# Four layers of gated cross-attention and routed experts on one core: attention and routing in 256-token chunks with scores in 32-row strips

## The chip, the cores and the metric

One core of a Trainium2 chip runs the whole program. The time is the device time of one execution in microseconds (us), from the first to the last instruction and what lies around them. TensorE is the matrix engine (PE in the profile, PEld its weight loads), VectorE is DVE, ScalarE is ACT, GpSimd is POOL, and SyncE (SP) issues most of the DMAs.

## What is computed

The input x has 4 sequences of 512 tokens with 128 features; each sequence has a context of 32 keys and an integer mask over the keys. Four layers follow one another. Each adds a gated cross-attention and then a gated mixture of experts to x:

```
for l in range(4):
    x = x + tanh(g_xattn[l]) * xattn_l(norm(x), ctx)    # 16 heads of 8 (layers 0, 1, 2); one head of 128 (layer 3)
    x = x + tanh(g_ffn[l]) * moe_l(norm(x))             # 8 experts, top 2 (layers 0, 1, 2) or top 1 (layer 3)
```

The layers differ. Layer 1's attention normalises the normalised tokens again, layer 0's router reads a second normalisation, layer 2's attention takes the mask, layer 1 has a capacity of 256 rows for each expert and choice. Layer 0 has one shared expert that all tokens pass, layer 2 has two; layers 1 and 3 have none. Every layer needs all tokens routed before its experts can run over rows gathered by expert, and all results back before the next layer's tokens are complete.

## The kernel before

x stays on chip as 16 tiles of 128 tokens. Each layer has two phases.

**Attention and routing.** Tiles go in 4 groups of 4 (one sequence each). For a group, `stats` and `root` make mean and 1/sqrt (VectorE and POOL), `scale_tokens` (L912) normalises, `transpose_tokens` (L609) and `queries` (L616) make the queries of 512 tokens. For each tile, `tile` then does: scores of all 16 heads as one product of 512 columns against `kblk`, in which each head's keys stand in that head's rows and zeros elsewhere (L651; layer 2's mask is added at L654); VectorE takes the maximum over each head's keys (L1178) and subtracts it (L1192); ScalarE takes the exponential (L965); TensorE transposes the 512 probabilities in four blocks (L628), ScalarE copies them out (L962), TensorE multiplies with `vblk`, values plus a column of ones for the sums (L664); VectorE divides (L1173, L1184); TensorE transposes (L672), projects (L636) and adds the bias (L639); VectorE adds into x (L1166). Four tiles later the group is routed: statistics, scaling into `pay`, transposes (L706; in layer 0 a second normalisation and L713), logits (L726, bias L730), the top two (L1224, L1227), ranks within each expert (L748 and L746), row numbers (L1245 to L1251), and POOL scatters the rows of 128 tokens by indirect DMA to a table in device memory (L523), eight for each group with top 2.

**Experts.** After the last group VectorE makes tables of which expert and rows each tile of the expert loop takes (`tables`), SyncE zeroes the padding (L374) and loads row tiles (L389). The loop (`experts`) transposes a row tile (L816), multiplies with the expert's weights (L827), applies the nonlinearity, multiplies again (L839), and POOL scatters the rows to `result` (L553). Layers 0 to 3 have 39, 32, 39 and 23 such tiles. Then SyncE loads `result` into `pay` (L413), 256 KB for each group and choice, and `combine` (L1430) adds the weighted rows into x at the head of the next layer.

The shared experts (`shared`: L788, L790, L801) are cut into parts, 3 for each group in layer 0 and 5 in layer 2. Parts begin at step 20 or 24 of the walk, and `rest_of_parts` runs all that remain ahead of the expert loop; in both layers all of them come before it.

**What sets the order.** Each engine runs its own program in a fixed order, and semaphores tie them. In the attention phase `walk` counts steps, one tile each; the table `AT` says at which distance behind a group's first tile each piece comes, and every engine walks the same steps. Banks of the accumulator memory are given to purposes by hand. At the start POOL makes all constants (L431 to L474) before VectorE and TensorE begin, and layer 0's context and its normalised copy are made together.

## Time and profile before

| | us |
|---|---|
| median of 3 runs | 871.07 |
| lowest and highest | 863.84, 880.53 |
| the profiled execution | 869.64 |
| its span, first to last instruction | 867.9 |
| mean granted TensorE clock | 0.799 of 2.4 GHz |

All rows are from the profiled execution. A stretch is given as start and end in us from the span's start. Layer 0's attention, routing and shared experts run to about 176, its expert loop to 262, layer 1's two phases to 396 and 464, layer 2's to 635 and 718, layer 3's to 803 and 857. Clocks are shares of full speed: 1.00 is 2.4 GHz and 0.50 is 1.2 GHz, and a mean between them is time spent at each.

### The profile page before, as it was taken

How to read it: one execution, taken by the hardware profiler on the slowest of the kernel's cores; microseconds unless marked ns; L12 is line 12 of the kernel's file. 1: busy time of each engine (PE TensorE's matmuls, PEld its weight loads, DVE VectorE, ACT ScalarE, POOL GpSimd, SP SyncE). 2: the span in 40 equal slices, each digit the busy share in tenths (PEclk: the TensorE clock that was granted, in tenths of full speed). 3: DMA queues.
4: the chain of work that ended last, by engine and by line, in shares of the span. 5: the costliest groups of instructions: out<-in, count | busy, mean ns of one | idle time of the engine just before them, and what ended most of it. 6: DMA issues, size and time to landing. Idle time of an engine off the chain costs nothing.

```text
span 867.9 us, 14743 instructions
## 1 busy us (share of the span) xinstructions
PE 639.9 (74%) x3800; PEld 506.8 (58%) x3801; DVE 403.8 (47%) x1624; ACT 312.7 (36%) x773; POOL 319.2 (37%) x440
## 2 busy tenths in 40 slices
PE   2799987677780789617992999987987781871993
PEld 2467674477670366517992466854577670661992
DVE  2562543455454766522434665424254555353333
ACT  2454333222231646322442445323122332431561
POOL 3111356334442222672552111563024452245342
PEclk9995557899995879657996799659999995555897
DMA  8940001121217000111214000112012213002213
GB/s 285 276 190 1 19 22 35 54 61 52 59 42 280 11 2 10 36 35 53 65 58 137 1 1 1 35 40 62 1 43 59 63 41 97 2 13 65 55 53 107
DMA packets 56055, 54.65 MB, mean 63 GB/s; under 512 B 8088, under 2 KB 50864, under 8 KB 54944
## 3 DMA queue, kind: packets, MB, share of 16 engines
q1 hardware_dynamic: 48160, 39.75, 15.4%
q0 software_dynamic: 7840, 14.25, 5.0%
q8 instruction: 24, 0.39, 0.2%
q14 instruction: 31, 0.25, 0.1%
HBM read 34.99 MB, written 20.86 MB: 64 GB/s over the span
## 4 chain that ended last, share of the span: by engine, by line
PE 57%; issue 16%; DVE 8%; ACT 6%; POOL 4%; DMA 3%; DVEq 2%; another core or an unknown queue 1%; SPq 1%; POOLq 0%; ACTq 0%
PE bank L827 14%; PE bank L839 10%; PE bank L664 6%; PE bank L651 5%; PE bank L788 2%; PE bank L816 2%; PE bank L790 2%; PE bank L628 2%; ACT xn L912 2%; PE bank L639 2%; PE bank L636 2%; PE bank L801 2%; PE bank L726 1%; DVE x L1430 1%
## 5 line engine op out<-in xcount | busy, mean ns | idle before, releaser
L553 POOL DMA_INDIRECT result<-xn,row x133 | 130.7, 982 | 220.0 <-DVE row L1382 178.0
L827 PE MATMUL bank<-xnT,gat 128*128 128x128 f32 x1064 | 150.4, 287 | 6.4 <-DVE gat L1390 3.0
L827 PEld LDWEIGHTS bank<-xnT,gat 128*128 128x128 f32 x1064 | 136.9, 201 | 9.8 <-ACT xnT L1017 4.9
L523 POOL DMA_INDIRECT slots<-pay,pos x112 | 111.9, 999 | 73.2 <-DVE pos L1251 40.5
L839 PE MATMUL bank<-w,hsh 128*128 (+1 forms) x752 | 110.8, 283 | 17.4 <-DVE hsh L1398 16.5
L839 PEld LDWEIGHTS bank<-w,hsh 128*128 128x128 f32 x752 | 97.9, 198 | 20.9 <-issue 20.7
L486 POOL TENSOR_SCALAR shift<-mv 128x4 f32<-128x4 f32 (+1 forms) x41 | 9.8, 240 | 233.4 <-DVE mv L1085 222.4
L664 PEld LDWEIGHTS bank<-vblk,probT 128*128 128x128 f32 x384 | 60.1, 232 | 39.5 <-ACT probT L962 25.6
L664 PE MATMUL bank<-vblk,probT 128*128 128x36 f32 x384 | 61.4, 313 | 12.9 <-ACT probT L962 12.9
L609 PE MATMUL bank<-ident,xn 128*128 128x128 f32 x64 | 15.2, 383 | 74.5 <-ACT xn L912 74.5
L1390 DVE TENSOR_SCALAR gat<-w 128x512 f32 (+1 forms) x133 | 57.2, 430 | 23.5 <-issue 18.1
L1017 ACT COPY xnT<-bank 128x128 f32<-128x128 f32 x133 | 35.4, 268 | 87.6 <-PE bank L816 80.2
L651 PE MATMUL bank<-kblk,qT 128*128 128x512 f32 x96 | 65.1, 772 | 1.3 <-ACT qT L952 1.3
L816 PE MATMUL bank<-ident,xg 128*128 128x128 f32 x133 | 38.5, 292 | 35.2 <-DMA xg<-slots 22.5
L1398 DVE TENSOR_TENSOR hsh<-hsh,bank 128x256 f32<-128x256 f32 x78 | 32.7, 420 | 60.6 <-ACT hsh L1025 55.6
L609 PEld LDWEIGHTS bank<-ident,xn 128*128 128x128 f32 x64 | 10.5, 195 | 80.2 <-ACT xn L912 67.4
L1025 ACT ACTIVATE hsh<-bank 128x256 f32<-128x256 f32 x78 | 30.2, 387 | 75.0 <-PE bank L827 67.4
L1409 DVE COPY xn<-bank 128x128 f32<-128x128 f32 x110 | 31.5, 286 | 38.0 <-PE bank L839 37.9
L1430 DVE SCALAR_TENSOR_TENSOR x<-pay,wts,x 128x128 f32<-128x128 f32 x112 | 31.9, 347 | 29.4 <-DMA pay<-result 27.2
L488 POOL TENSOR_TENSOR rstd<-rstd,minus_half 128x4 f32<-128x4 f32 (+1 forms) x41 | 43.7, 1065 | 3.4
L912 ACT ACTIVATE xn<-x,shift,rstd 128x128 f32<-128x128 f32 x64 | 26.3, 482 | 45.3 <-POOL shift L489 45.0
L816 PEld LDWEIGHTS bank<-ident,xg 128*128 128x128 f32 x133 | 19.7, 149 | 38.4 <-issue 32.3
(224 smaller groups left out, 1107.3 us busy)
## 6 DMA issues: line engine op xcount, KB each, us to landing
xg<-slots SPq DMA_DIRECT2D x133, 64.5 KB
w<-in_w SPq DMA_DIRECT2D x4, 2048.0 KB, 11.3
pay<-result SPq DMA_DIRECT2D x28, 256.0 KB, 4.6
w<-in_w SPq DMA_DIRECT2D x1, 2560.0 KB, 19.0
w<-in_w SPq DMA_DIRECT2D x1, 2304.0 KB, 13.9
result<-xn,row POOLq DMA_INDIRECT x133
slots<-zeros SPq DMA_DIRECT2D x1, 2064.0 KB, 25.5
slots<-pay,pos POOLq DMA_INDIRECT x112
```

Source lines behind the costliest of these rows:

```text
L488: own(pool.tensor_tensor(rstd[i][:, lo:hi], rstd[i][:, lo:hi], minus_half[:, lo:hi], ALU.pow))
L523: pool.indirect_dma_start(out=(slots1 if l == 1 else slots)[:, :], out_offset=bass.IndirectOffsetOnAxis(ap=pos[:, t, k:k + 1], axis=0), in ...
L553: pool.indirect_dma_start(out=result[:, :], out_offset=bass.IndirectOffsetOnAxis(ap=row[:, i:i + 1], axis=0), in_=ysb[:, q, :], in_offset= ...
L651: last = pe.matmul(out, qT[:, g % 2, n % GT * P:(n % GT + 1) * P], kblk[:, g].rearrange("p h k -> p (h k)"), start=True, stop=l != 2)
L664: last = pe.matmul(bank[6][:, c * VW:(c + 1) * VW], probT[:, n % 2, c, :], vblk[:, n // GT, c, :], start=True, stop=True)
L816: pe.transpose(bank[k % 2][:, 0:P], xg[:, q, 0:D], ident[:]).then_inc(Z["t_x"], 1)
L827: last = pe.matmul(bank[2 + p][:, c * P:(c + 1) * P], wide[:, p, c * P:(c + 1) * P], xgT[:, p, :], start=True, stop=True)
L839: last = pe.matmul(bank[6 + k % 2][:, 0:D], hid[:, k % 2, c * P:(c + 1) * P], w2f[:, bass.ds(e * (nf * D) + c * D, D)], start=c == 0, stop ...
L912: last = act.activation(dst(t), src(t), ACT.Identity, bias=shift[i][:, lo + t:lo + t + 1], scale=rstd[i][:, lo + t:lo + t + 1])
L1017: act.copy(xgT[:, k % 2, :], bank[k % 2][:, 0:P]).then_inc(Z["t_xT"], 1)
L1390: dve.tensor_scalar(wide[:, k % 2, :], w1f[:, bass.ds(e * WIDE, WIDE)], 1.0, None, ALU.mult).then_inc(Z["t_w"], 1)
L1430: last = dve.scalar_tensor_tensor(x[:, t, :], pay[:, k, t, 0:D], wts[:, t, k:k + 1], x[:, t, :], ALU.mult, ALU.add)
```

## The change

The attention phase is written anew, the expert loop is kept.

- Tokens go in 8 chunks of 256 (`CT` = 2 tiles), and every step of a layer, chunk by chunk, has a time in one table (`STEPS`, a chunk every 7 units). `order` sorts all steps of a layer by that time, and each engine runs its own in this order. Counters of who filled and who read each bank replace the semaphores for each purpose.
- Scores are made twice. `scores` makes them token by token, in 32-row strips: strip c holds four heads, its queries and its keys lie in partitions 32c to 32c+31, and its result goes to bank c. VectorE reduces them to maxima only, TensorE transposes the maxima, ScalarE copies them. `scores_t` makes the scores again, transposed, in the same strips; `less_max` subtracts the maxima by a product; ScalarE takes the exponential of 1024 columns at once straight into `probT`. The subtraction on VectorE, the four transposes of probabilities for each tile and their copy are gone.
- The second normalisations of layers 0 and 1 are folded into the first by arithmetic on the variance (`TWICE`); their scaling, transposes and roots are gone. One `bn_stats` takes two tiles, and there is no `bn_aggr`. Layer 0's router takes its scale and bias afterwards (`router0`, `lnb`); layer 2's logit bias is added on VectorE.
- Ranks carry a running count from chunk to chunk in `picks[:, i, 0]`. Scatters come four for each chunk, each with a time of its own.
- Layer 3 has chunks of 256 as well, every 6 units; its softmax's sum comes with the exponential.
- `bank` now names four score banks and tq, pv, tr, pj in the order in which the expert loop uses banks. All of layer 2's shared parts (`LATE` is empty) come ahead of its expert loop; four score banks and pj serve them.
- Results come back in 16 loads of 128 KB instead of 8 of 256 KB for top 2, and the output in 8 stores. The weights of a layer's choices (`weights`, `exp_logits`) are made after the expert loop, layer 1's expert bias is added inside its loop.
- POOL makes only the identity at the start; VectorE clears the rest; other constants are made between POOL's steps for chunks. Layer 0's context is transposed at once and its normalised copy later. The first load takes 256 tokens; the mask is loaded four times, once for each strip; keys (`kd`) and `vblk` have two buffers.

The core of the diff:

```diff
+CT = 2
+CH = CT * P
+NCH = TOK // CH
...
+PERIOD = 7.0
+AFTER = 0.3
+STEPS = dict(CMB=0, ST=1.6, ROOT=2.6, SC=4.0, T=5.4, Q=6.4, A=7.6, MT=9.4, B1=9.7, B2=10.6, PV=12.4, OT=15.6,
+             PJ=16.8, STR=18.0, ROOTR=19.0, SCR=20.4, R2=21.0, RT=22.0, PC=22.6, LG=23.0, RK=24.6,
+             S00=26.0, S01=27.3, S10=28.6, S11=29.9)
...
+    if l < 3:
+        w.update(CX=(end + 11.4, 1, 1), SH=(end + 12.8, 2, len(shared_parts(l, False))))
...
+    w.update(TAB=(end + w["RK"][0] + 1.2, 1, 1), SPR=(end + w["RK"][0] + 5.5, 1, 1))
...
+def order(l, steps, late=0.0):
+    told = [(s[0], s[1]) if isinstance(s, tuple) else (s, 0.0) for s in steps]
+    return [(s, i) for _, _, s, i in sorted(
+        (WHEN[l][s][0] + WHEN[l][s][1] * i + extra, n, s, i)
+        for n, (s, extra) in enumerate(told) if s in WHEN[l] for i in range(WHEN[l][s][2]))]
...
+            def root(l, i):
+                pool.wait_ge(Z["a_stat"], nth(l, i) + 1)
+                own(pool.tensor_tensor(rstd[:, i], var[:, i], minus_half[:, 0:CT], ALU.pow))
+                pool.tensor_tensor(shift[:, i], nmean[:, i], rstd[:, i], ALU.mult).then_inc(Z["a_root"], 1)
...
-                    last = pe.matmul(out, qT[:, g % 2, n % GT * P:(n % GT + 1) * P],
-                                     kblk[:, g].rearrange("p h k -> p (h k)"), start=True, stop=l != 2)
...
+            def scores(l, i):
...
+                for t in range(CT):
+                    for c in range(NC):
+                        group = slice(c * KEYS, (c + 1) * KEYS)
+                        last = pe.matmul(sc[:, c, t * P:(t + 1) * P], qT[group, i % 2, t * P:(t + 1) * P],
+                                         kd[group, l % 2, b, :], start=True, stop=l != 2)
...
+            def transpose_max(l, i):
+                pe.wait_ge(Z["sc_read"], taken("A", l, i))
+                pe.wait_ge(Z["tr_read"], free("MT", l, i))
+                pe.transpose(tr[:, 0:P], mxp[:, i % 2].rearrange("p c n -> p (c n)"),
+                             ident[:]).then_inc(Z["tr_full"], 1)
+
+            def scores_t(l, i):
...
+                for c in range(NC):
+                    group = slice(c * KEYS, (c + 1) * KEYS)
+                    pe.matmul(sc[:, c, CH:2 * CH], kd[group, l % 2, b, :], qT[group, i % 2], start=True, stop=False)
...
+            def less_max(l, i):
+                pe.wait_ge(Z["tr_read"], taken("MT", l, i))
...
+                for t in range(CT):
+                    for c in range(NC):
+                        group = slice(c * KEYS, (c + 1) * KEYS)
+                        last = pe.matmul(sc[:, c, CH + t * P:CH + (t + 1) * P],
+                                         negsel[group, t].rearrange("p j k -> p (j k)"), mxT[group, i % 2],
+                                         start=False, stop=t == CT - 1)
+                last.then_inc(Z["sc_full"], 1)
...
+            def exponentials(l, i):
+                act.wait_ge(Z["sc_full"], full("B1", l, i))
+                if i >= 2:
+                    act.wait_ge(Z["pv_full"], full("PV", l, i - 2))
+                act.activation(probT[:, i % 2], sc[:, :, CH:2 * CH], ACT.Exp, scale=SCALE[l]).then_inc(Z["sc_read"], 1)
...
+            def statistics(st, l, i):
+
+                dve.drain()
+                dve.bn_stats(st[:], x[:, tiles_of(i)].rearrange("p t d -> p d t"))
...
+            def maxima(l, i):
+                dve.wait_ge(Z["sc_full"], full("A", l, i))
...
+                dve.tensor_reduce(mxp[:, i % 2, :, 0:CT * HC], sc[:, :, 0:CH].rearrange("p c (r k) -> p c r k", k=KEYS),
+                                  AX.X, ALU.max).then_inc(Z["sc_read"], 1)
```

## Rows read from the trace of the kernel before

**Rows 1.** Page, parts 1 and 2: busy time by engine; clock in slices of 21.7 us.
```profile
PE 639.9 (74%) x3800; PEld 506.8 (58%) x3801; DVE 403.8 (47%) x1624; ACT 312.7 (36%) x773; POOL 319.2 (37%) x440
...
PEclk9995557899995879657996799659999995555897
```
**Rows 2.** Page, part 4: the chain that ended last, shares by engine.
```profile
PE 57%; issue 16%; DVE 8%; ACT 6%; POOL 4%; DMA 3%; DVEq 2%; another core or an unknown queue 1%; SPq 1%; POOLq 0%; ACTq 0%
```
**Rows 3.** Stretches: start:end, length, busy us of PE, PEld, DVE, ACT, POOL, clock, DMA.
```profile
30.00:128.00 98.00, 90.73 (x386) 66.56 (x385) 49.07 (x182) 42.57 (x94) 27.23 (x45) 0.68 0.24 94
...
290.00:362.00 72.00, 58.79 (x319) 43.64 (x319) 46.72 (x181) 39.48 (x88) 22.69 (x39) 0.83 0.03 10
362.00:396.00 34.00, 8.66 (x58) 7.62 (x58) 10.77 (x60) 6.03 (x13) 22.90 (x26) 0.55 0.13 39
...
484.00:562.00 78.00, 76.05 (x405) 52.39 (x405) 45.54 (x165) 36.10 (x80) 19.08 (x31) 0.89 0.03 10
...
602.00:636.00 34.00, 28.86 (x138) 17.81 (x136) 9.92 (x15) 7.00 (x13) 0.00 (x0) 1.00 0.03 9
721.00:786.00 65.00, 43.07 (x170) 32.49 (x170) 33.81 (x180) 23.73 (x52) 23.11 (x41) 0.50 0.14 38
```
**Rows 4.** Timeline of TensorE at 2.4 GHz: start, us, engine, line, operation, count.
```profile
40.03 1.08 PE L664 MATMUL bank<-vblk,probT 128*128 128x36 f32 x8 [1.42 <-ACT probT L962]
...
41.09 0.60 PE L609 MATMUL bank<-ident,xn 128*128 128x128 f32 x4
41.52 0.60 PE L628 MATMUL bank<-ident,prob 128*128 128x128 f32 x4
```
**Rows 5.** Timeline at 2.4 GHz, one shared expert's second product.
```profile
142.31 1.86 PEld L801 LDWEIGHTS bank<-w,hsh 128*128 128x128 f32 x16
142.42 1.95 PE L801 MATMUL bank<-w,hsh 128*128 128x128 f32 x16
```
**Rows 6.** Timeline of TensorE at 1.2 GHz, values of one tile.
```profile
353.92 1.92 PE L664 MATMUL bank<-vblk,probT 128*128 128x36 f32 x8 [2.61 <-ACT probT L962]
```
**Rows 7.** Chain over layer 2's shared experts: start, us, what.
```profile
606.80 3.84 PE bank L801 x32
610.64 0.86 PE bank L788 x2
...
618.92 3.84 PE bank L801 x32
```
**Rows 8.** Groups by shape, whole span: line, operation, count, busy us, mean ns.
```profile
L523 POOL DMA_INDIRECT slots<-pay,pos x112 | 111.9, 999 | 73.2 <-DVE pos L1251 40.5 <-issue 32.5 <-ACT pay L988 0.3
...
L488 POOL TENSOR_TENSOR rstd<-rstd,minus_half 128x4 f32<-128x4 f32 x40 | 43.1, 1077 | 3.3
...
L1192 DVE TENSOR_TENSOR prob<-bank,mx 128x512 f32<-128x512 f32 x48 | 32.7, 682 | 0.7
...
L1430 DVE SCALAR_TENSOR_TENSOR x<-pay,wts,x 128x128 f32<-128x128 f32 x112 | 31.9, 347 | 29.4 <-DMA pay<-result 27.2 <-issue 0.5
...
L694 PE MATMUL bank<-v,probT 32*128 32x128 f32 x32 | 8.3, 436 | 0.0
```
**Rows 9.** Timeline: layer 0's first transposes and scores; first expert tiles.
```profile
12.53 1.08 PE L609 MATMUL bank<-ident,xn 128*128 128x128 f32 x4 [12.53 <-ACT xn L912]
...
30.22 1.06 PE L651 MATMUL bank<-kblk,qT 128*128 128x512 f32 x1
...
175.91 0.38 PE L816 MATMUL bank<-ident,xg 128*128 128x128 f32 x2
...
396.19 1.07 PE L816 MATMUL bank<-ident,xg 128*128 128x128 f32 x2 [17.46 <-DMA xg<-slots]
...
634.71 0.38 PE L816 MATMUL bank<-ident,xg 128*128 128x128 f32 x2
```
**Rows 10.** Chain: expert results landing ahead of layers 1 and 2.
```profile
264.87 3.26 DMA pay<-result
...
465.27 3.35 DMA pay<-result
```

More of the change, by code:

```diff
@@ new lines, in bank_counts @@
+def bank_counts():
+    counts, uses, seen, ends = {}, {}, {}, []
+    for l in range(LAYERS):
+        for s, i in order(l, PE_STEPS):
+            key = (s, l, i)
+            if s == "SH":
+                of = 2 if l == 3 else l
+                g, part = shared_parts(of, l == 3)[i]
+                if part < 2 * NSH[of]:
+                    continue
+                s, key = "SY", ("SY", of, g)
+            if s in BANK:
+                b = BANK[s]
+                counts[key] = uses.get(b, 0), seen.get(b, 0), TAKERS.get(s, 1)
+                uses[b] = uses.get(b, 0) + 1
+                seen[b] = seen.get(b, 0) + TAKERS.get(s, 1)
+        ends.append(dict(seen))
+    return counts, ends
@@ L308, in numbers, with group_before @@
+        def group_before(of, g):
+            return (of, g - 1) if g else (0, NG - 1)
+        PARTS = [0]
+        for l in range(LAYERS):
+            PARTS.append(PARTS[-1] + sum(part_of(l, j)[2] < 2 * NSH[part_of(l, j)[0]]
+                                         for j in range(WHEN[l]["SH"][2])))
         def numbers(engine, table, start, n, top):
@@ L544, in _ @@
+            step = {"CONST": constants, "CONST2": more_constants, "ROOTC": context_root, "ROOT": root, "ROOTR": root_routed,
+                    "S00": scatter_rows(0, 0), "S01": scatter_rows(0, 1),
+                    "S10": scatter_rows(1, 0), "S11": scatter_rows(1, 1)}
+            for l in range(LAYERS):
+                for s, i in order(l, step):
+                    step[s](l, i)
                 base = tile_base(l)
@@ new lines, in transpose_routed, with logits @@
+            def transpose_routed(l, i):
+                pe.wait_ge(Z["r_sc"], nth(l, i) + 1)
+                pe.wait_ge(Z["tr_read"], free("RT", l, i))
+                for t in range(CT):
+                    last = pe.transpose(tr[:, t * P:(t + 1) * P], pay[:, 0, i * CT + t, 0:D], ident[:])
+                last.then_inc(Z["tr_full"], 1)
+            def logits(l, i):
+                pe.wait_ge(Z["tr_read"], taken("RT", l, i))
+                pe.wait_ge(Z["pj_read"], free("LG", l, i))
+                if l == i == 0:
+                    pe.wait_ge(r0_done, 1)
+                for t in range(CT):
+                    n = (i * CT + t) * P
+                    last = pe.matmul(lg[:, t, :], xfT[:, n:n + P], router0[:] if l == 0 else router[l], start=True, stop=True)
+                last.then_inc(Z["pj_full"], 1)
@@ L1418, in step, with combine @@
                         copy_y(s - 2, k - 2, e.get(k - 2))
-                    if k == n:
-                        weights(l)
+                    if l == 1 and not full and k < NG:
+                        xs = x[:, k * GT:(k + 1) * GT]
+                        dve.tensor_tensor(xs, xs, brow[:].unsqueeze(1).to_broadcast([P, GT, D]), ALU.add)
                 steps(dve, n, step, (mybir.EngineType.DVE, l))
-            def combine(l, g):
-                dve.wait_ge(back[g], 16 * sum(TOPK[:l + 1]))
+            def combine(l, i):
+                dve.wait_ge(back[i], 16 * sum(TOPK[:l]))
@@ L1461, in _ @@
+            steps_dve = [(s, 0) for s in ("MASKS", "CSTAT", "CNORM", "PREP", "CMB", "ST", "STR", "R2", "RI3", "TAB")] + [
+                (s, AFTER) for s in ("CX0", "LNB", "A", "PV", "PJ", "LG", "RK", "A3", "PV3", "CX", "SH", "SPR")]
+            for l in range(LAYERS):
+                for s, i in order(l, steps_dve):
+                    step[s](l, i)
                 experts(l)
-            for g in range(NG):
-                combine(LAYERS - 1, g)
+                weights(l)
+            for i in range(NCH):
+                combine(LAYERS, i)
```

1311 lines of the change are left out of this document (645 added, 666 removed).

## The prediction

> **What bounds the kernel now.** I read the page's busy times first, then the chain, then stretches by stage. TensorE is busy 74% of the span, the next engine 47% [rows 1], and 57% of the chain that ended last is TensorE's, 16% issue [rows 2]. The clock line shows slices at 9 and slices at 5: both levels, 2.4 and 1.2 GHz, occur all along [rows 1]. The stretches show where. Layer 0's 16 tiles take 98 us with TensorE busy 90.7 at a mean clock of 0.68, layer 1's 72 us with 58.8 at 0.83, layer 2's 78 us with 76.1 at 0.89; layer 3's stage is 65 us with 43.1 at 0.50 [rows 3]. So attention is TensorE's own work in layers 0 and 2 and nearly so in layer 1. Then come stretches of another kind: layer 1's tail, 34 us with TensorE busy 8.7 and POOL 22.9 (row scatters), and layer 2's shared experts, 34 us with TensorE at 28.9 [rows 3]. The expert loops are the same text in both kernels and are priced at no change.
>
> The stages that the change touches run from the start or the landing of expert results (268.1 for layer 1, 468.6 for layer 2 [rows 10]) to the first expert tile (175.9, 396.2, 634.7 [rows 9]): 176, 128 and 166 us, and layer 3's.
>
> **Unit prices for TensorE.** A 4-byte product is two instructions, each with a load. At 2.4 GHz sixteen loads take 1.86 us and their multiplies 1.95 beside them [rows 5]: 0.12 per pair of 128 columns, set by loads of 0.116. 36-column multiplies cost 0.135 (8 in 1.08 [rows 4]), also the load; I use 0.13. A 512-column instruction costs 0.43 (two in 0.86 [rows 7]), so 256 columns 0.215. A transpose is a single instruction: the next four start 0.43 us after the first four [rows 4], 0.11 each. At 1.2 GHz the eight take 1.92 [rows 6], 1.8 times as long. With 2.4 GHz for a share f of the time the mean clock is 0.5+0.5f, so f is 0.36, 0.66 and 0.78 in layers 0, 1, 2, and work priced at 2.4 GHz stretches by 1/(f+(1-f)/1.8): 1.40, 1.18, 1.11.
>
> Test on the kernel before, for 256 tokens in layer 1: scores 4x0.43, probability transposes 8x0.11, values 16x0.13, output transposes 0.22, projection 4x0.12, half a group's two transposes and queries 0.87, logits 0.48: 6.7 us, times 1.18 is 7.9; measured 72/8 = 9.0, factor 1.13. The same gives 7.4 in layer 0 (bias rows, a second transpose; 10.4 against 12.25) and 8.1 in layer 2 (mask, logit bias; 9.0 against 9.75). Ranks are left out on both sides. I take 1.13, the middle of 1.18, 1.13 and 1.08, as what engines wait for one another.
>
> **The change, part by part.**
> Per chunk of 256 tokens TensorE keeps: transposes 7x0.11 = 0.77 (tokens, outputs, routing, the maxima), queries 0.43, values 2.08, projection 0.48, logits 0.48: 4.2 us, and 4.7 in layers 0 and 2 with one bias row of 256 columns twice. Gone are the eight probability transposes, the 512-column scores, layer 0's second transpose, layer 2's logit bias.
> New are the scores, twice, on strips of 32 rows: first pass 16 instructions of 128 columns, second 8 of 256, the maxima's subtraction 16 of 128. No row shows strips beside each other. The nearest row is 32-row products one after another, 32 instructions in 8.3 us at 0.50 clock [rows 8], 0.26 each: no cheaper than a 128-row one (1.92/8 = 0.24 [rows 6]). In file the passes cost 32x0.12+8x0.215 = 5.5 us. If multiplies overlap and only loads queue: 40x0.116 = 4.6. If four strips (four partition ranges, four banks) run as one: 1.4. I take 3.0, the middle of 4.6 and 1.4, because loads and multiplies already overlap in [rows 5]; layer 2's mask adds 12 bf16 strip instructions, 0.5 (0.15 to 1.1). Work per chunk: 7.7, 7.2, 8.2 us; times stretch and 1.13: 12.2, 9.6, 10.3.
>
> The Trainium skill, page TensorEngine Tiling (Array Packing), section Theoretical Speedup, promises up to 4 times for a contraction of at most 32, which would make 1.4 of the 5.5; the same page's Key Properties says that changing the tiling mode drains the engine, which speaks against it, as each chunk enters and leaves that mode. No run here shows either.
>
> Other engines, per chunk. POOL: four scatters of 0.999 with a gap of 32.5/112 = 0.29 [rows 8], 5.2 us, and two roots of at most 1.08 [rows 8]: 7.4. That is the floor for a chunk. VectorE was busy 45.5 us for eight chunks in layer 2 [rows 3], 5.7 each; two subtractions of 0.682 [rows 8] go, and small statistics and picks come twice as often: about 6, and 7.4 with a chunk's combine, four products of 0.347 [rows 8]. ScalarE is lighter (no probability copies, one pass of exponentials). At 9.6 to 12.2 all are hidden; with faster strips POOL comes next.
>
> Waits. The second pass waits for nothing new until the subtraction, which needs the maxima reduced (VectorE), transposed (TensorE), copied (ScalarE). Queued behind the waiting instruction on TensorE stand other chunks' steps, since all engines walk one list of times; between a chunk's scores and its transposed maxima stand the routing transposes, output transposes and logits of earlier chunks, 0.9 us, and then the second pass itself, 1 to 2 us. That covers a reduction over 1024 columns; uncovered it would cost about 1.5 us a chunk, which the factor 1.13 holds (0.13x7.2 is 0.9).
>
> Edges. Layer 0: first token transposes start at 12.5, first scores at 30.2 [rows 9], behind POOL's constants and both context paths. Now the constants move between POOL's chunk steps, the first load is 256 tokens, and the normalised context comes later. I put those transposes 4 us sooner, and scores as far behind as copy, queries, copy take, 4 us: 13 (8 if nothing else is late, 20 if the context's keys are). Then eight chunks, the shared experts, and 5 us of drain. A shared group in layer 2 repeats every 12.1 us (606.80 to 618.92 [rows 7]); layer 0's has two parts fewer of 1.72 and half the second product: 6.8. In both kernels all shared parts stand ahead of the expert loop, so that half of the title changes nothing. Layer 0 ends at 13+8x12.2+27+5 = 142.6 against 175.9.
> Layer 1: first scores 8 us after landing; behind the last chunk 25 us remain (its way from scores to projection, routing, four scatters, landing): 33+8x9.6 = 110 against 128. The tail of 34 us shrinks, because scatters of a chunk go out every 9.6 us for 5.2 of issue, where a group's eight came at once.
> Layer 2: 9+8x10.3+48.2+5 = 144.6 against 166.1; tables, padding and scatters hide under shared parts.
> Layer 3: VectorE and TensorE have the same work in twice as many steps; no gain, 8 us either way. The moved weights and the last exponentials sit in the wait for results to land (3.3 us [rows 10]); uncovered they cost 2 us a layer. SP issues twice as many loads of half size, a chunk needing two every 9 us: hidden.
>
> Sum: 33.3+18+21.5 = 73 us. From the profiled execution, 869.6 us: **797**. The median shown is 871.1, 0.2% away.
>
> **Rivals.**
> *Strips run together.* 3.0 becomes 1.4: chunks 9.6, 7.5, 7.8 by the same factors, 24.9 in sum instead of 32.1, 58 us more gain: 739; with 2.4 GHz throughout, POOL's 7.4 sets all three: 718. For it: separate partitions and banks, which is the page's rule. Against it: [rows 8], where nothing ran beside.
> *Loads stay in file.* 4.6 (mask 1.1): chunks 14.7, 11.7, 13.0, sum 39.4, 58 us less than forecast: 855, a gain of 15; with no overlap at all 885. For it: 0.12 per pair is a load price already [rows 5].
> *The clock stays at 1.2 GHz, slower than before.* Layer 0 ran on at half clock with TensorE busy, and layer 3 all through at 0.50 [rows 3]. The new chunk has no 512-column scores, the transposes and 36-column values remain, so TensorE may not leave the lower level in layers 0 to 2. Then 7.7+7.2+8.2 = 23.1 times 1.8 and 1.13 is 47, 15 above the forecast's 32.1, eight times: 916. It decides from a sum of 41.2 us, a mean clock of about 0.59 in the three stretches. Against it: layer 2 held 0.89.
>
> **How the numbers follow.** Forecast 0.42 (750 to 845 by strips 2 to 4 us), strips together 0.27, loads in file 0.18, low clock 0.13. Range 720 to 885: below lies strips together at full clock (0.05), above most of the low clock (0.11). A measurement here can tell about 2% (852 to 889 is no change). Faster: 0.42+0.27+0.08 of the loads case = 0.77; same 0.10; slower 0.13.
>
> **What would show it.** Right: first scores of layer 0 near 13 us; a chunk every 12, 9.6 and 10.3 us; strip products of one pass overlapping in TensorE's timeline, 3 us per chunk; layer 1's tail under 25 us; POOL's idle time before scatters small. Wrong: the pair price of strips at 0.12 or 0.03, a mean clock in the attention stretches under 0.6 or at 1, chunks spaced by POOL or VectorE, or gaps in which TensorE waits in its fixed order for a step whose input is late.

## The result: 942.27 us, and the profile after

The changed kernel takes 942.27 us (median of 10 runs, 939.15 to 952.32) against 873.59 us for the kernel before in the same comparison (10 runs, 861.07 to 883.74): ratio 1.0897, interval 1.0841 to 1.0953. It is slower by 9%, outside the range and on the other side of the forecast. Ratios compare fast runs alone: a run more than 1.5% above the fastest of its kernel in the same comparison is left out. The profiled execution took 944.41 us with a span of 942.6.

The page after, parts 1, 2 and 4: busy times, the clock in slices of 23.6 us, the chain by engine. They answer to [rows 1, 2].
```profile
PE 690.9 (73%) x4490; PEld 556.7 (59%) x4491; DVE 381.6 (40%) x1484; ACT 280.9 (30%) x745; POOL 305.6 (32%) x392
...
PEclk9999999899985555558995555559999895555797
...
PE 68%; issue 10%; ACT 8%; DVE 7%; DMA 3%; DVEq 1%; POOL 1%; SPq 1%; another core or an unknown queue 1%; POOLq 0%; ACTq 0%
```
TensorE is busy 51 us longer and holds 68% of the chain instead of 57%. The other engines do less than before. The clock line has changed its shape: before, 9s and 5s were mixed everywhere; after, there are three solid blocks of 5, and they are the attention of layers 1, 2 and 3. Layer 0's 9s are no measurement, as shown below.

Stretches after, from the first to the last scores of layers 0 to 3 (start:end, length, busy us of PE, PEld, DVE, ACT, POOL, clock, DMA); they answer to [rows 3].
```profile
18.00:126.00 108.00, 86.61 (x538) 67.19 (x538) 38.93 (x156) 31.93 (x73) 34.33 (x58) 1.00 0.41 124
287.00:386.00 99.00, 78.43 (x508) 60.28 (x504) 41.87 (x151) 31.20 (x70) 30.16 (x45) 0.52 0.13 52
501.00:611.00 110.00, 89.69 (x623) 68.53 (x627) 41.01 (x146) 30.17 (x71) 31.02 (x46) 0.50 0.05 18
790.00:855.00 65.00, 41.37 (x154) 28.02 (x154) 32.46 (x159) 25.29 (x81) 22.68 (x36) 0.50 0.04 11
```
Layers 1 and 2 went from 0.83 and 0.89 to 0.52 and 0.50. Layer 0 shows 1.00, but its instructions last as long as those at 0.50: TensorE's timeline has the first pass of strips (L676) at 1.24 us in layer 0 and in layer 1.
```profile
110.68 1.24 PE L676 MATMUL sc<-kd,qT 32*128 32x128 f32 x16 [0.56 <-issue]
...
342.86 1.24 PE L676 MATMUL sc<-kd,qT 32*128 32x128 f32 x16 [0.46 <-ACT qT L1001]
344.03 0.69 PE L776 MATMUL tr<-ident,pay 128*128 128x128 f32 x2
345.42 0.66 PE L730 MATMUL tr<-ident,o 128*128 128x128 f32 x2 [0.70 <-ACT xfT L1023]
...
347.01 1.24 PE L698 MATMUL sc<-qT,kd 32*128 32x256 f32 x8
348.18 1.22 PE L741 MATMUL pj<-attnw,oT 128*128 128x128 f32 x4
349.33 1.24 PE L712 MATMUL sc<-mxT,negsel 32*128 32x128 f32 x16
...
352.47 0.44 PE L654 MATMUL tq<-ident,xn 128*128 128x128 f32 x2 [1.72 <-ACT xn L963]
...
356.47 1.24 PE L676 MATMUL sc<-kd,qT 32*128 32x128 f32 x16 [0.46 <-ACT qT L1001]
```
The record of the clock says nothing before its first change (about 146 us here), and the views count that time as 1.00; durations tell better. What the reader is to see in this chunk: the three strip passes (L676, L698, L712) take 1.17 us each from their start to the next one's start, 3.5 in all, at half clock. They do run together. And TensorE stands idle 0.70 + 1.72 + 0.46 = 2.9 us of 13.6. This chunk is one of the shorter ones. Those that repeat, one of each of layers 0, 1 and 2:
```profile
94.86:110.68 15.82, 13.07 (x82) 10.15 (x82) 5.77 (x25) 4.83 (x11) 6.07 (x8) 1.00 0.06 18
371.38:386.42 15.04, 12.16 (x79) 9.41 (x80) 6.24 (x25) 4.88 (x11) 5.76 (x8) 0.50 0.05 16
594.40:610.65 16.25, 13.60 (x93) 10.40 (x93) 6.18 (x24) 4.63 (x11) 5.77 (x9) 0.50 0.06 17
```
TensorE works 12.2 to 13.6 us in them and waits 2.65 to 2.9. So the scores follow each other every 15.8 us in layer 0, mostly 15.0 in layer 1, 16.25 in layer 2 and 9.5 in layer 3; forecast for the first three were 12.2, 9.6 and 10.3. The first chunks of a layer come sooner, so that the means are 15.5, 14.3 and 15.6.

| from first expert tile to first expert tile | before | after | difference |
|---|---|---|---|
| start to layer 0 | 175.9 | 189.4 | +13.5 |
| layer 0 to 1 | 220.3 | 233.9 | +13.6 |
| layer 1 to 2 | 238.5 | 269.9 | +31.4 |
| layer 2 to 3 | 168.2 | 186.0 | +17.8 |

These add up to 76 us; the two profiled executions differ by 75. The expert loops take the same in both: the 1064 instructions of their first product are busy 150.4 us before and 150.9 after.

### The profile page after: what moved, and what is told of

The parts are those of the page before. It is cut to its first block, busy times and chain, and to the rows that moved or that the text cites. A ratio compares the mean times of both kernels' runs of the same rounds, so it can differ in the third digit from the quotient of the medians.

```text
span 942.6 us, 16092 instructions
## 1 busy us (share of the span) xinstructions
PE 690.9 (73%) x4490; PEld 556.7 (59%) x4491; DVE 381.6 (40%) x1484; ACT 280.9 (30%) x745; POOL 305.6 (32%) x392
## 4 chain that ended last, share of the span: by engine, by line
PE 68%; issue 10%; ACT 8%; DVE 7%; DMA 3%; DVEq 1%; POOL 1%; SPq 1%; another core or an unknown queue 1%; POOLq 0%; ACTq 0%
PE sc L869 14%; PE pv L722 8%; PE tr L881 4%; PE pj L881 4%; PE tq L664 3%; PE sc L676 3%; PE sc L712 3%; PE sc L698 3%; PE pj L741 3%; PE pj L843 3%; ACT xn L963 2%; PE sc L832 2%; PE sc L858 2%; PE sc L834 2%; PE pj L786 2%
## 5 line engine op out<-in xcount | busy, mean ns | idle before, releaser
L588 POOL DMA_INDIRECT result<-ysb,row x133 | 130.5, 981 | 221.6 <-DVE row L1454 172.1
L869 PE MATMUL sc<-xgT,gat 128*128 128x128 f32 x1064 | 150.9, 288 | 4.0 <-ACT xgT L1062 3.3
L869 PEld LDWEIGHTS sc<-xgT,gat 128*128 128x128 f32 x1064 | 137.5, 202 | 7.0 <-ACT xgT L1062 4.8
L722 PEld LDWEIGHTS pv<-vblk,probT 128*128 128x128 f32 x384 | 83.5, 329 | 0.4 <-issue 0.4
L722 PE MATMUL pv<-vblk,probT 128*128 128x36 f32 x384 | 82.2, 395 | 0.0
L881 PE MATMUL tr<-w,hsh 128*128 (+1 forms) x384 | 57.1, 285 | 10.3 <-DVE hsh L1470 9.3
L858 PE MATMUL sc<-ident,xg 128*128 128x128 f32 x133 | 38.5, 292 | 31.5 <-issue 16.3
L881 PE MATMUL pj<-w,hsh 128*128 (+1 forms) x368 | 53.1, 279 | 10.7 <-DVE hsh L1470 10.7
L881 PEld LDWEIGHTS tr<-w,hsh 128*128 128x128 f32 x384 | 50.4, 199 | 12.6 <-issue 12.6
L881 PEld LDWEIGHTS pj<-w,hsh 128*128 128x128 f32 x368 | 46.7, 193 | 12.4 <-issue 12.4
```

What stands on the lines that cost most here:

```text
L588: pool.indirect_dma_start(out=result[:, :], out_offset=bass.IndirectOffsetOnAxis(ap=row[:, i:i + 1], axis=0), in_=ysb[:, q, :], in_offset= ...
L722: last = pe.matmul(heads[:, t * NC + c, :], probT[:, i % 2, c, t * P:(t + 1) * P], vblk[:, l % 2, i // CB, c, :], start=True, stop=True)
L858: pe.transpose(bank[k % 2][:, 0:P], xg[:, q, 0:D], ident[:]).then_inc(Z["t_x"], 1)
L869: last = pe.matmul(bank[2 + p][:, c * P:(c + 1) * P], wide[:, p, c * P:(c + 1) * P], xgT[:, p, :], start=True, stop=True)
L881: last = pe.matmul(bank[6 + k % 2][:, 0:D], hid[:, k % 2, c * P:(c + 1) * P], w2f[:, bass.ds(e * (nf * D) + c * D, D)], start=c == 0, stop ...
```

## The experiments

Three theories stood at the start. Theory 1: the new chunk never brings TensorE up to 2.4 GHz, and its work at 1.2 GHz is the period. Theory 2: the waits of the fixed order set the period, the clock is a by-product. Theory 3: the 32-row products hold the clock down, whatever stands beside them. Most times are of single runs and stand beside a run of the kernel before on the same chip. Runs of the kernel before spread from 861 to 884 us in the comparison above, so a difference of less than some 20 us between two single runs shows nothing by itself; what decides then is the trace.

**Dense products added in the waits: fill_waits and fill_more.** A helper puts products that nobody reads into a bank which TensorE owns at that moment:
```
+FILL = [{'T': [('tq', 2)], 'A': [('tr', 1)], 'OT': [('pj', 1)]}] * 3 + [{'RT': [('sc', 3)], 'T': [('sc', 1)]}]
...
+                pe.wait_ge(Z[b + "_read"], SEEN[s, l, i].get(b, 0))
...
+                        pe.matmul(out[:, 0:CH], attnw[:, 0, :], attnw[:, 1:3, :], start=True, stop=True)
...
+                    fill(l, s, i)
                     step[s](l, i)
```


> Adds to every chunk of the changed kernel 4 products of 256 columns on TensorE whose outputs nobody reads, put ahead of the steps that wait (2 ahead of the token transposes, 1 ahead of the scores, 1 ahead of the transposes of the heads' output; in layer 3: 3 ahead of the routing transposes, 1 ahead of the token transposes). At 1.2 GHz one takes about 0.85 us by the queries' rows, so that 3.4 us of it stand against 2.7 us of waiting per chunk. Theory 1 (TensorE stays at 1.2 GHz because it does too little in each chunk, and the chunk period is TensorE's work at that clock): the clock of the stretches 327:387 and 550:615 goes from 0.5 to 0.9 or more, the periods fall from 15.8, 15 and 16.3 to 10 to 11 us, the total to 820 to 850. Theory 2 (the fixed order's waits for ACT, DVE and POOL set the period, the clock is a by-product): the clock rises, but the periods stay above 13.5 us and the total above 895. Theory 3 (the small strip products hold the clock down whatever stands beside them): the clock stays at 0.5, the periods grow by up to 1 us, the total is 945 to 970.

> The same with 8 products of 256 columns in every chunk (3 ahead of the token transposes, 2 ahead of the scores, 2 ahead of the transposes of the output, 1 ahead of the projection; layer 3: 5, 2 and 1). Theory 1: even where 4 were too few, 8 raise the clock; 8 x 0.43 = 3.4 us at 2.4 GHz on top of some 7 us of work: periods 11 to 12.5 us, total 850 to 880. Theory 2: clock up, periods 14 us or more, total 905 or more. Theory 3: clock stays at 0.5, 6.8 us of products against 2.7 us of waits, periods 19 to 20 us, total 1030 to 1060.

Measured: 897.98 us with 4 products (before 875.4), 911.12 with 8. So more work on the busiest engine makes the kernel 44 us faster. Stretches of fill_waits, layers 0 to 2:
```profile
18.00:109.00 91.00, 81.86 (x594) 60.62 (x592) 38.91 (x155) 32.18 (x73) 32.98 (x57) 0.87 0.48 147
268.00:356.00 88.00, 77.79 (x563) 59.01 (x562) 41.94 (x151) 31.56 (x70) 30.42 (x45) 0.73 0.16 60
467.00:559.00 92.00, 78.46 (x673) 59.31 (x671) 40.27 (x146) 29.75 (x70) 29.48 (x44) 0.79 0.05 16
```
The clock rises to 0.73 and 0.79 in layers 1 and 2, not to the 0.9 of theory 1, and falls again for single chunks. Layer 0's 0.87 counts the time before the record's first change, at 41.6 us, as 1.00, though the first passes there last 1.24 us; with that time at half clock it is 0.74. A piece of its timeline at 2.4 GHz (L703 is the second strip pass, L717 the subtraction, L681 the first pass, L912 the added products):
```profile
295.90 0.71 PE L703 MATMUL sc<-qT,kd 32*128 32x256 f32 x8
296.55 0.71 PE L746 MATMUL pj<-attnw,oT 128*128 128x128 f32 x4
297.19 0.73 PE L717 MATMUL sc<-mxT,negsel 32*128 32x128 f32 x16
297.85 0.21 PE L802 MATMUL pv<-picks,onesb 128*128 128x32 bf16 x2
...
302.32 0.59 PE L912 MATMUL tr<-attnw 128*128 128x256 f32 x2
302.94 0.73 PE L681 MATMUL sc<-kd,qT 32*128 32x128 f32 x16
303.60 0.44 PE L781 MATMUL tr<-ident,pay 128*128 128x128 f32 x2
```
Strips take 0.65, 0.66 and 0.66 us from start to start, 2.0 together. Ten of the 21 periods are 10.2 to 11.6 us, with at most 4.8 us of each at 1.2 GHz; the other eleven are 12.7 to 18.3, with 6.8 us or more at 1.2 GHz. With 8 products the clock is 0.89 (0.84 counted as above), 0.96 and 0.89; periods without any time at 1.2 GHz are 10.6 to 13.2 us, and four of 17.4 to 18.3 each have 10.2 us of it. Theory 2 expected periods above 13.5 and 14 us with the clock up; none of the periods spent wholly at 2.4 GHz is that long. Yet both totals lie in its ranges (above 895 and 905) and outside those of theory 1 (820 to 850, 850 to 880): the long chunks, in which the clock falls, come back in fill_tuned.

**One burst at the head: burst.** Each of layers 1 to 3 gets 24 products ahead of its first token transposes, where TensorE stands idle 11 us and its clock falls.
```
+FILL = [{}] + [{('T', 0): [('tq', 24)]}] * 2 + [{('T', 0): [('tq', 24)]}]
```


> Adds 24 products of 256 columns (10.4 us at 2.4 GHz) at one place in each of layers 1 to 3: ahead of the first token transposes, where TensorE stands idle 11 us after the expert loop and its clock falls to 1.2 GHz. Theory 1: the clock is 1.0 at the first scores and falls to 0.5 within the next chunks; the heads gain 2 to 5 us each, total 930 to 942. The rival that the idle head is the cause and the chunks by themselves would hold the clock: the clock stays at 0.9 or more through layers 1 and 2, their periods are 9 to 11 us, total 850 to 880 (layer 0 has no burst and stays at 15.8).

Measured: 943.57 (before 875.4), nothing gained. Stretches of burst in layer 1: the head with its burst, then the chunks.
```profile
274.00:288.00 14.00, 12.18 (x56) 9.95 (x56) 5.39 (x21) 2.80 (x6) 2.96 (x4) 1.00 0.49 139
288.00:300.00 12.00, 8.22 (x65) 6.82 (x69) 3.32 (x9) 2.99 (x6) 0.89 (x2) 0.60 0.95 357
300.00:312.00 12.00, 9.36 (x66) 7.34 (x66) 3.64 (x10) 3.76 (x8) 1.78 (x4) 0.50 0.03 10
```
The first scores run at 2.4 GHz, and the clock is down within the first chunk. A good start is not kept; the chunk itself is what loses it.

**Without strips: full_rows.** In layers 0 and 1 the keys' blocks and the selector are padded with zeros to 128 rows (they lie where layer 2's first expert weights come to lie, which are loaded a layer later). The lines are shortened to their operands:
```
-    qT[group, i % 2, t * P:(t + 1) * P], kd[group, l % 2, b, :]
+    qT[:, i % 2, t * P:(t + 1) * P], kd4[:, l % 2, c, b, :]
...
-    negsel[group, t].rearrange("p j k -> p (j k)"), mxT[group, i % 2]
+    negsel4[:, c, t, :], mxT[:, i % 2]
```


> In layers 0 and 1 the three passes of 32-row products are made with all 128 rows (the keys' blocks and the selector padded with zeros), so many instructions as before, none side by side. By the load-bound rows (about 0.12 us per pair of a 128-column load and product at 2.4 GHz, 0.22 at 1.2, 0.3 and 0.6 for one of 256 columns) the 40 pairs take 6.4 us at 2.4 GHz and 12.5 at 1.2, against 2.0 and 3.6 as strips. Theory 3 (the strips hold the clock down): clock 0.9 or more in layers 0 and 1, periods 13 to 14 us, total 910 to 930. Theory 1: too little to say by itself; if the clock rises it is because TensorE is then busier: both give the same here, and what tells them apart is the run with added products. If the clock stays at 0.5: periods 23 to 25 us, total 1060 to 1090.

Measured: 959.6 (before 875.4). Layer 1, from its first to its last scores:
```profile
300.00:405.00 105.00, 82.79 (x508) 73.89 (x508) 41.60 (x151) 31.71 (x70) 28.96 (x44) 0.83 0.13 49
```
The clock went to 0.83 there and to 0.81 in layer 0, and the periods stayed at about 15 us in layer 1 and 16 to 20 in layer 0: products on whole rows bring the clock back and cost as much as it gives, or more. The expected 13 to 14 us were too low, because the clock again did not hold. What the probability transposes, which also left with the change, do for the clock was not tried apart.

**The same fill on 32 rows: fill_strips.** This tells idle time from the kind of work. In layers 0 to 2 places, number and columns are those of fill_waits, but each product uses 32 rows; layer 3 gets none. Against fill_waits:
```
-  pe.matmul(out[:, 0:CH], attnw[:, 0, :], attnw[:, 1:3, :], start=True, stop=True)
+  pe.matmul(out[:, 0:CH], attnw[0:KEYS, 0, :], attnw[0:KEYS, 1:3, :], start=True, stop=True)
```


> As the run fill_waits in layers 0 to 2 (4 products of 256 columns per chunk at the same places, nothing in layer 3), but each product uses 32 rows of the array instead of 128. If it is TensorE's idle time that lowers the clock, a 32-row product fills it as well: periods of 11 to 13.5 us, first expert tile of layer 1 at about 388, total 895 to 905. If the clock answers to how much of the array works (theory 3 in a new form: 32-row products count for little), the clock stays at 0.5, the periods 15 to 16.5 us, the total 935 to 955.

Measured: 972.85 (before 872.77), 30 us slower than without and 18 above the range of the branch that came true. Stretches of layers 1 and 2:
```profile
295.00:402.00 107.00, 104.64 (x563) 78.09 (x562) 42.11 (x151) 30.96 (x70) 30.48 (x45) 0.50 0.13 49
519.00:636.00 117.00, 114.67 (x678) 85.33 (x681) 40.98 (x146) 29.90 (x71) 31.33 (x46) 0.50 0.05 16
```
TensorE is busy 98% of both stretches, and its clock stays at 1.2 GHz; with 128-row products at the same places it was busy 85 to 88% at 0.73 and 0.79. So it isn't TensorE's waiting that keeps this chunk slow. The Trainium skill, page TensorE: Matmul & The Clock Gate, section What's actually happening, has the gate set by how busy the engine has recently been; by a reading of that as the profile's busy share these two rows would stand at the upper level. They do not, and the measurement decides. Theory 3 as first put (strips hold it down whatever stands beside them) had fallen with fill_waits; what is left of it is that strips don't bring the clock up. What is left of theory 1 is that a chunk's period follows TensorE's clock; "too little work" cannot mean too little busy time.

**Layer 3's order: l3_order.** Layer 3's loss is another one; its clock was 0.50 before too [rows 3]. One period of its timeline after:
```profile
825.76 1.06 PE L753 MATMUL pv<-kT,qT 128*128 128x32 f32 x4 [0.56 <-ACT qT L998]
...
827.08 0.22 DVE L1254 TENSOR_REDUCE nmx<-pv 128x2 f32<-128x64 f32 x1
827.33 0.29 ACT L1031 ACTIVATE mxp<-pv,nmx 128x32 f32<-128x32 f32 x1 [1.62 <-DVE nmx L1254]
...
827.87 0.87 ACT L970 ACTIVATE pay<-x,shift_r,rstd_r 128x128 f32<-128x128 f32 x2
...
828.79 0.69 PE L776 MATMUL tr<-ident,pay 128*128 128x128 f32 x2 [1.97 <-issue]
...
830.04 0.59 PE L761 MATMUL tr<-ident,mxp 128*32 128x128 f32 x2 [0.55 <-ACT xfT L1023]
...
831.21 1.22 PE L768 MATMUL pv<-v,probT 32*128 32x128 f32 x4
...
832.36 0.69 PE L654 MATMUL tq<-ident,xn 128*128 128x128 f32 x2
...
833.51 1.22 PE L664 MATMUL tq<-xT,attnw 128*128 128x256 f32 x2
...
835.29 1.06 PE L753 MATMUL pv<-kT,qT 128*128 128x32 f32 x4 [0.56 <-ACT qT L998]
```
Scores, maximum, exponentials, the routing copy behind them on ACT, the transposes, values, the next chunk's transposes and queries: one after another, 9.5 us, though TensorE works 6.1 of them. In the experiment the next chunk's first half stands inside this one's second half, and the scores have a bank of their own.
```
-STEPS3 = dict(CMB=0, ST=1.6, ROOT=2.6, SC=4.0, T=5.4, Q=6.4, A3=7.4, RI3=9.0, PT3=9.2, PV3=10.2,
-              STR=11.8, ROOTR=12.6, SCR=13.8, RT=15.2, LG=16.2, RK=17.6, S00=19.0, S01=20.3)
+STEPS3 = dict(CMB=0, ST=1.4, ROOT=2.6, SC=4.2, T=5.6, Q=7.8, A3=10.0, RI3=12.2, PT3=12.6, PV3=15.0,
+              STR=16.0, ROOTR=16.8, SCR=18.0, RT=19.2, LG=20.6, RK=22.8, S00=24.0, S01=25.3)
...
-        sc3 = pv[:, S30:S30 + CT * KEYS].rearrange("p (t k) -> p t k", t=CT)
+        sc3 = sc[:, 0, 0:CT * KEYS].rearrange("p (t k) -> p t k", t=CT)
```


> Only layer 3's order is changed, and its scores get a bank of their own: token transposes, queries and scores of the next chunk stand between the exponentials and the probabilities' transposes of this one, so that a chunk's steps no longer follow each other inside one period. If the 9.5 us period of layer 3 is the chain scores, maximum, exponentials, routing copy, transposes, values, next token transposes (in-order engines, one after the other), it falls to 6.5 to 7.5 us and the total by 10 to 20 us, to 922 to 932. If the clock (0.5 there) or DVE's work (4.7 us a chunk) sets it, it stays above 9 us and the total within 5 us of 942.

Measured: 930.37 (before 872.77), period 7.4 us at the same clock of 0.50. The chain it was. The later runs of the changed kernel keep this order.

**More dense products at better places: fill_tuned.** Nine per chunk.
```
+FILL = [{'T': [('tq', 3)], 'A': [('tr', 1)], 'OT': [('tq', 3)], 'MT': [('tq', 1)], 'PJ': [('tq', 1)]}] * 3 + [{}]
```


> Layer 3's order as in l3_order, and in layers 0 to 2 nine products of 256 columns per chunk, at the places where the trace of fill_waits and fill_more shows TensorE waiting while its clock falls: 3 ahead of the token transposes, 1 ahead of the scores, 3 ahead of the output's transposes, 1 ahead of the maxima's transposes, 1 ahead of the projection. Theory 1: clock 0.9 or more in all three attention stretches, periods 11 to 12 us without the 14 to 18 us ones that fill_waits still has; total 845 to 875, at or below the kernel before. If the clock still falls as often as in fill_more: periods 13 us on average, total 885 to 900.

Measured: 880.82 (before 872.77). The clock is 1.00 (0.96 with the 7 us before the record's first change at half clock), 0.95 and 0.89, yet periods of 13.4 us in layer 0 and two of 18.4 in layer 2, each with 10.2 us at 1.2 GHz, are left: neither branch exactly. A new wait shows, and the clock falls right behind it. Rows of fill_tuned in layer 2, three engines: mask products that end the scores, DVE's maximum, ACT's routed copy, GpSimd's fourth scatter.
```profile
498.26 0.23 PE L687 MATMUL sc<-every,maskT 32*128 32x128 bf16 x4
...
499.66 0.98 POOL L539 DMA_INDIRECT slots<-pay,pos  x1 [0.30 <-issue]
501.55 1.23 DVE L1245 TENSOR_REDUCE mxp<-sc 128x32 f32<-128x1024 f32 x1 [2.58 <-remote]
501.59 0.37 ACT L1036 COPY xfT<-tr 128x256 f32<-128x256 f32 x1 [4.04 <-remote]
```
The scores end at 498.5, DVE's earlier work at 499.0; both readers start 2.6 us after that, together, 0.9 us behind the end of the fourth scatter. In the first chunks of layers 0 to 2, which have no scatters beside them, the maximum starts within 0.07 us of the scores' end or of DVE's earlier work. In both 18.4 us chunks TensorE stands idle for the late copy (until 502.1 and 547.4), and the record has the clock down from 503.2 and 547.6. So in these chunks theory 2 was right: the wait comes first.

**The scatters moved: tuned_scat; the transposes moved: tuned_rt.**
```
tuned_scat:
-             S00=26.0, S01=27.3, S10=28.6, S11=29.9)
+             S00=30.7, S01=31.0, S10=31.3, S11=31.6)
tuned_rt:
-             PJ=16.8, STR=18.0, ROOTR=19.0, SCR=20.4, R2=21.0, RT=22.0, PC=22.6, LG=23.0, RK=24.6,
+             PJ=16.8, STR=18.0, ROOTR=19.0, SCR=20.4, R2=21.0, RT=22.8, PC=23.0, LG=24.0, RK=25.6,
```


> fill_tuned with GpSimd's four routing scatters of a chunk put behind the root of the first normalisation instead of right behind the root of the routing normalisation (layers 0 to 2). In fill_tuned DVE's maximum starts up to 2.7 us after the scores end, and ACT's copy of the routed tokens with it, only in chunks during which scatters run, and close to the end of the fourth scatter; without scatters it starts 0.06 us after. If the scatters delay these two, the maximum starts within 0.2 us of the scores' end, TensorE's waits for the routed copy (2.0 us in layer 2) go, the 18.4 us periods of layer 2 with them: total 855 to 872. If the delay has another source (TensorE's or DVE's own queue), it stays and the total is within 6 us of 881.

> fill_tuned with the routing transposes behind the output's transposes, and logits and ranks 1 us later in the order (layers 0 to 2). If the delay of the two signals comes from the scores being followed by the routing transposes on TensorE, the maximum starts within 0.2 us of the scores and the total falls to 855 to 872; if it comes from the scatters, the maximum stays 0.5 to 2.6 us late, only TensorE's wait for the routed copy moves: total 870 to 885.

Measured: 860.14 and 946.98 (before 870.92). In tuned_scat the maximum starts at most 0.5 us after the scores' end in all chunks but two, the last of layers 0 and 2, where scatters still run beside it, and no period is above 14.8 us: the chunks of 17 us and more are gone with the late readers. The same place in layer 2:
```profile
500.73 0.97 POOL L539 DMA_INDIRECT slots<-pay,pos  x1 [0.30 <-issue]
...
505.20 0.23 PE L687 MATMUL sc<-every,maskT 32*128 32x128 bf16 x4
...
505.77 1.22 DVE L1245 TENSOR_REDUCE mxp<-sc 128x32 f32<-128x1024 f32 x1
505.84 0.37 ACT L1036 COPY xfT<-tr 128x256 f32<-128x256 f32 x1 [1.35 <-PE tr L781]
```
tuned_rt, outside both of its branches, made things worse for a reason of its own: TensorE now waits ahead of the routing transposes for ACT's copy of the output (14.8 us in 21 waits) and ahead of the logits for VectorE (12.0 in 18), neither of which it did in fill_tuned, the clock of its attention stretches is 0.75, 0.86 and 0.77, and most periods are 16 to 20 us. It decides nothing.

**Fewer products: lean_scat, leaner.** 7 and 5 per chunk, with both changes of order.
```
+FILL = [{'T': [('tq', 3)], 'A': [('tr', 1)], 'OT': [('tq', 2)], 'PJ': [('tq', 1)]}] * 3 + [{}]   (lean_scat)
+FILL = [{'T': [('tq', 3)], 'A': [('tr', 1)], 'OT': [('tq', 1)]}] * 3 + [{}]                       (leaner)
```


> tuned_scat with 7 instead of 9 added products (2 instead of 3 ahead of the output's transposes, none ahead of the maxima's). 0.9 us less work per chunk at 2.4 GHz: if the clock holds as in tuned_scat, 15 to 20 us less than that run; if it falls more often, one chunk in three costs 4 to 5 us more and the total is the same or 10 us more.

> lean_scat with 5 instead of 7 added products per chunk (1 ahead of the output's transposes, none ahead of the projection). 0.86 us less work per chunk at 2.4 GHz, 20 us in all: 822 to 830 if the clock holds at 0.9 or more in layers 0 to 2; if it falls to 0.8 as in fill_waits with 4 products, chunks of 14 us or more come back and the total is 845 to 870.

Measured: 842.02 (before 870.92) and 844.46 (before 881.32, the median of seven runs from 868.03 to 890.8). They ran on different chips, and lean_scat took 853 to 861 us on leaner's (lean_timed, below), so which of the two is better is not shown. What leaner's trace shows is three chunks of 14.6 to 15.8 us, each with 10 us or more at 1.2 GHz, where lean_scat's longest is 13.3. Stretches of lean_scat, layers 0 to 2:
```profile
19.00:105.00 86.00, 76.65 (x635) 57.65 (x634) 39.13 (x156) 31.88 (x72) 32.48 (x56) 0.92 0.50 151
257.00:336.00 79.00, 68.60 (x617) 53.98 (x616) 41.28 (x151) 31.25 (x70) 28.64 (x43) 0.95 0.17 65
444.00:525.00 81.00, 73.86 (x712) 55.51 (x711) 40.13 (x146) 29.90 (x70) 28.38 (x43) 0.98 0.06 20
```
Layer 0's record starts at 12.3 us, so its 0.92 stands. Set against the rows after, the way from first to last scores is 22, 20 and 29 us shorter, with more work done on it.

**The order alone, and a timed run: order_only, lean_timed.** order_only is lean_scat without its products (no FILL).

> The changed kernel with the two changes of order alone (layer 3's order, and the scatters behind the root of the first normalisation), without any added product. Theory 1 (the clock): layers 0 to 2 stay at 0.5 with periods of 14.5 to 16.3 us, the total is 920 to 932 (l3_order was 930). If the order of the scatters is what brought fill_tuned's 881 to 860 and would do as much by itself: periods 13 to 14 us and a total of 890 to 905.

> lean_scat again, timed in rounds: 838 to 848 us, 2.5 to 4 per cent below the kernel before.

Measured: order_only 939.84 (before 881.32), 8 above theory 1's range, with periods of mostly 15 to 16.9 us in layers 0 to 2 and a clock of 0.50 in layers 1 and 2. The late maximum is gone there too (under 0.1 us in 21 of 24 chunks; in the last of each layer 0.5 to 1.3), and it gains nothing: at 1.2 GHz no period got shorter by it. So what fill_tuned gained by the order of the scatters (21 us between two single runs on two chips; in the traces, 18.4 us periods that are gone) it gains only with the clock up. lean_timed: 857.91 (4 runs, 853.13 to 860.9); it is set against the three quickest of the seven runs of the kernel before (868.03, 871.01 and 878.78). The ratio is 0.983, interval 0.970 to 0.995: better than the kernel before by 1.7%, with 0.5 to 3% possible, so that a gain of 2% is not shown, and outside the 838 to 848 that the single 842 promised. In its profile one chunk of layer 0 took 16.2 us and two of layer 2 about 13.5, so the clock still falls at times.

**The kernel before with dense work added: before_fill.**
```
                     out = bank[2 + n % 2][:]
+                    pe.matmul(out, qT[:, g % 2, n % GT * P:(n % GT + 1) * P],
+                              kblk[:, g].rearrange("p h k -> p (h k)"), start=True, stop=True)
                     last = pe.matmul(out, qT[:, g % 2, n % GT * P:(n % GT + 1) * P],
```


> The kernel before with each of its 512-column score products of layers 0 to 2 issued twice (the first one is overwritten by the second): 1.0 us more of dense work per 128 tokens at 2.4 GHz, at a place where TensorE often waits up to 1.8 us next. If the kernel before also loses by its low clock (0.68, 0.83, 0.89 in its layers 0 to 2), the clock rises above 0.95 there and the total falls to 845 to 865. If its waits and not its clock set its time, the 48 products of 1.0 us are paid in part: 875 to 905.

Measured: 881.59 (before 872.77). In the stretches of [rows 3] the clock went from 0.68 to 0.88, 0.83 to 0.84 and 0.89 to 0.91; layer 0's:
```profile
30.00:128.00 98.00, 89.72 (x450) 61.09 (x449) 53.87 (x216) 47.59 (x103) 34.44 (x56) 0.88 0.27 98
```
The added products were busy 52.2 us, and the kernel neither paid that nor gained. This is the second branch by the total, but the layers differ: layer 0's first expert tile came at 166.0 instead of 175.9, and layer 2's came 255.5 us behind layer 1's instead of 238.5. So in layer 0, where the clock rose, the dense work paid also in the kernel before, by some 10 us in this single run, and in layer 2 it cost 17.

## Why the prediction was wrong

**What bounds the kernel**: right. TensorE sets attention, and more so after.

**Unit prices and work per chunk**: near. The repeating chunks' 13.07, 12.16 and 13.60 us at 1.2 GHz are 7.3, 6.8 and 7.6 at 2.4 by the prediction's 1.8, against 7.7, 7.2 and 8.2 forecast. Strips were put at 3.0 us; they measure 2.0 at 2.4 GHz, nearer to the rival *strips run together* (1.4) than to the loads in file (4.6). The Trainium skill, page TensorEngine Tiling (Array Packing), section Theoretical Speedup, has up to 4 times; the trace agrees in kind: the first pass took 0.66 us where sixteen loads and products in file would take 16x0.12 = 1.9 [rows 5], so 2.9 times. The rows above show no gap between a pass and the product behind it; a cost of entering or leaving the strips that lies inside a pass they cannot show.

**The stretch factors**: this is the step that failed. "1.40, 1.18, 1.11" were read from the clock of the kernel before and carried over to a chunk of other products. The right factor was 1.8 in all three layers. With it the prediction's own working gives 7.2x1.8x1.13 = 14.6 us for layer 1 (15.0 in the repeating chunks, 14.3 in the mean), 15.7 for layer 0 (15.8, 15.5) and 16.7 for layer 2 (16.25, 15.6). That it comes so near is partly luck, since the work was put 5 to 8% too high and the waits too low. Of the 147 us between 797 and the profiled 944.41, some 106 are these chunks: eight times the 13.3 by which the sum of the means, 45.4, exceeds the forecast's 32.1. The clock isn't a property of a layer but of what stands in its chunks, and the change took out the 512-column, 128-row score products and put 32-row ones in their place. fill_waits, fill_strips and full_rows show each side of that: 128-row products bring the clock up, 32-row products at the same places don't, and scores on 128 rows bring it up too.

**The rival *clock stays at 1.2 GHz***: this is what happened, and its sum of periods, 47 us, is that of the repeating chunks (15.8+15.0+16.25 = 47.1; 45.4 by the means). Its chance of 0.13 was the misjudgement. "Against it: layer 2 held 0.89" argued from products that the change removes. Its 916 is 28 below the profiled 944.41; layer 3 alone is 17.8, and the edges below are more than the rest.

**Edges**: layer 0's first scores came at 18.24 us, within 8 to 20, not at 13. A second step failed at the other end. Behind the eighth chunk's period the forecast put 27+5 us in layer 0 and 48.2+5 in layer 2 up to the first expert tile. After, these stretches are:
```profile
142.20:189.40 47.20, 32.84 (x136) 19.83 (x134) 19.07 (x79) 7.92 (x17) 10.04 (x11) 0.89 0.11 31
627.00:693.20 66.20, 52.73 (x241) 33.02 (x240) 23.89 (x80) 12.82 (x25) 9.49 (x11) 0.92 0.08 23
```
TensorE's 32.8 and 52.7 us in them are what was forecast for all; its waits, 14.4 and 13.5 us, were put at nothing. The longest are those of the shared experts' second product for VectorE (7.1 and 5.2 us). The kernel before had 47.9 and 72.7 us there, from the end of its stretches [rows 3] to the first expert tiles [rows 9], and lean_scat, with the clock up in its chunks, still has 43.7 and 68.5. So 28 us of the miss lie here, and raising the clock of the chunks does not bring them back.

**Layer 3**: "no gain, 8 us either way" was wrong by size, with 17.8 us lost (the table's last line). Twice as many steps in a chain that one period has to walk through were priced as work, not as latency; in l3_order the same interval is 168.5 us, so the order and the bank of its own give all of it back.

**Shared experts**: both kernels have them ahead of the expert loop, and nothing in the runs speaks against pricing their place at nothing. Their length was forecast too short, as said under the edges.

**Waits**: the factor 1.13 stood for TensorE's idle time; after, it is 1.21, 1.24 and 1.19 in the repeating chunks (15.82/13.07, 15.04/12.16, 16.25/13.60). It was somewhat low, and strips that cost less than forecast made up for it.

## What to carry to other kernels

A clock mix belongs to the instructions that made it: before carrying a mean clock over to a changed loop, list which dense, full-array products the change removes, and price the loop at both levels. A filler that does nothing useful can pay where TensorE's clock is what a stage waits for, but find first, by timelines at both levels, where the other engines become late, since at the lower level such waits are hidden. In a fixed order, a loop that holds a chunk's whole chain within one period is bound by latency, and halves of two chunks side by side cure it.

## What the runs showed of the hardware

- A stretch with TensorE busy 104.64 of 107 us stayed at 0.50, and one busy 77.79 of 88 was granted 0.73: the busy share by itself does not tell the level.
- After a burst of 10.5 us at 2.4 GHz the clock was back at 1.2 within the first chunk (1.00, 0.60, 0.50 in the three stretches).
- The views show the clock as 1.00 until the first change on record (146 us in the changed kernel), while the first strip pass lasts 1.24 us there as it does at 0.50.
- Four strips of 32 rows run together: 16 instructions in 0.66 us at 2.4 GHz, 1.17 at 1.2.
- While GpSimd's scatters run, DVE's maximum and ACT's copy of the routed tokens started up to 2.7 us after TensorE's last product for them and their own earlier work; with the scatters elsewhere the delay is gone in all chunks but the last ones, which still have scatters beside them. That it goes with the scatters is shown; by which way they delay two readers of TensorE's results stays open.
